# Second maxima of two cross attentions in two pieces, sums before values, and three weight products moved, in an eight-core decoder kernel

## What was changed

The first row block's maxima stay one reduction. The second block's are split: bank 0 of four (step `mx.1`) ahead of the first block's shifted query, and the other three banks (`mx.2`) behind it. In B the query projection of row block 1 goes ahead of the scores of block 0, and the prior of block 1 moves to another bank. The products `cent` times `d_wqkv` (`W.c1`) go from the middle of stage C to a place ahead of B's first query projection; the product with `d_woT` stays there as `W.c3`. The sums of all pieces come ahead of the values of the last ones in E, and of each row block in B. The zero matmuls are placed anew. All exponentials are taken by head row across four banks. Lines of tables only are left out of the diff.

```diff
-    A.y.0 A.yt.0 A.y.1 A.yt.1 W.c0 B.k B.pri.0 B.spr.0 W.b0 B.q.0 B.spr.1 B.pri.1 B.s1.0 B.q.1 B.s1.1 B.sh.0 B.s2.0 B.sh.1 B.s2.1
-    B.den.0 B.pv.0 B.den.1 B.yp.0 B.yt.0 B.y.0 B.pv.1 C.lg.0 C.s.0 B.yp.1 B.yt.1 B.y.1 C.g.0 C.lg.1 C.u.0 C.g.1 W.c1 C.u.1 C.s.1 C.ths.0 C.g.2 C.zs.0 C.th.0 C.u.2 C.g.3 C.z.0 C.th.1 C.u.3 C.ths.1 C.z.1 C.th.2 D.tqk.0 C.zs.1 C.th.3 C.z.2 D.kv.0 D.s1.0 C.z.3 D.u D.tqk.1 D.s1.1 D.kv.1 D.s1.2 D.s1.3 D.o.0 D.o.2 D.o.3 E.k D.av E.v D.prev busy.3.2 D.y
-    busy.3.4 W.b1 E.spr E.q.0 E.q.1 E.pri E.s1.0 E.s1.1 E.sh.0 E.s2.0 E.sh.1 E.s2.1 E.pv.0 E.pv.1 E.pv.2 E.pv.3 E.yp E.y
+    A.y.0 A.yt.0 A.y.1 A.yt.1 W.c0 B.k B.pri.0 B.spr.0 W.b0 W.c1 B.q.0 B.spr.1 B.pri.1 B.q.1 B.s1.0 B.s1.1 B.sh.0 busy.3.2 B.s2.0 busy.4.2 B.sh.1 busy.7.3 B.s2.1
+    B.den.0 B.den.1 B.pv.0 B.pv.1 B.den.2 B.den.3 B.yp.0 B.yt.0 B.y.0 B.pv.2 B.pv.3 C.lg.0 C.s.0 B.yp.1 B.yt.1 B.y.1 C.g.0 C.lg.1 C.u.0 C.g.1 W.c3 C.u.1 C.s.1 C.ths.0 C.g.2 C.zs.0 C.th.0 C.u.2 C.g.3 C.z.0 C.th.1 C.u.3 C.ths.1 C.z.1 C.th.2 D.tqk.0 C.zs.1 C.th.3 C.z.2 D.kv.0 D.s1.0 C.z.3 D.u D.tqk.1 D.s1.1 D.kv.1 D.s1.2 D.s1.3 D.o.0 D.o.2 D.o.3 E.k D.av E.v D.prev busy.3.2 D.y busy.3.4 W.b1 E.spr E.q.0 E.q.1 E.pri E.s1.0 E.s1.1 E.sh.0 busy.3.3 E.s2.0 busy.4.2 E.sh.1 busy.7.3 E.s2.1 E.den.0 E.pv.0 E.den.1 E.pv.1 E.den.2 E.den.3 E.pv.2 E.pv.3 E.yp E.y
...
-    A.xc A.kz A.vs A.exp.0 A.exp.1 A.exp.2 A.cw A.pT.0 A.pT.1 A.pT.2 A.oT.0 A.oT.1 B.vs W.c0 B.pri.0 B.kz.0 W.b0 B.kz.1 B.pri.1
-    B.qz.1 B.exp.0 B.exp.1 B.exp.2 B.exp.3 C.pl.0 C.ths.0 C.th.0 C.th.1 W.c1 C.pl.1 C.hTs.0 S.silu C.hT.0 C.ths.1 C.th.2 C.hT.1 C.th.3 C.hTs.1
+    A.xc A.kz A.vs A.exp.0 A.exp.1 A.exp.2 A.cw A.pT.0 A.pT.1 A.pT.2 A.oT.0 A.oT.1 B.vs W.c0 B.pri.0 B.kz.0 W.b0 B.kz.1 W.c1 B.qz.1 B.pri.1 B.exp.0 B.exp.1 B.exp.2 B.exp.3 C.pl.0 C.ths.0 C.th.0 C.th.1 W.c3 C.pl.1 C.hTs.0 S.silu C.hT.0 C.ths.1 C.th.2 C.hT.1 C.th.3 C.hTs.1
...
-    B.stats.0 B.aggr.0 B.x.0 B.stats.1 B.aggr.1 B.xn.0 B.x.1 B.xn.1 B.qz.0 B.mx.0 B.q2.0 B.mx.1 B.q2.1
+    B.stats.0 B.aggr.0 B.x.0 B.stats.1 B.aggr.1 B.xn.0 B.x.1 B.xn.1 B.qz.0 B.mx.0 B.mx.1 B.q2.0 B.mx.2 B.q2.1
...
-    D.norm E.stats E.aggr E.xn E.qz.0 E.qz.1 E.mx.0 E.cl.0 E.q2.0 E.mx.1 E.cl.1 E.q2.1
+    D.norm E.stats E.aggr E.xn E.qz.0 E.qz.1 E.mx.0 E.cl.0 E.mx.1 E.q2.0 E.mx.2 E.cl.1 E.q2.1
...
             def w_c1():
                 pe.wait_ge(sem("wD_in"), 16)
+                mm(ps[:, 2, 0:384], cent, W["d_wqkv"], start=True, stop=True).then_inc(sem("W.c1m"), 1)
+
+            def w_c3():
                 pe.wait_ge(sem("B.rden"), due("B.rden", 2))
-                mm(ps[:, 2, 0:384], cent, W["d_wqkv"], start=True, stop=True)
-                mm(ps[:, 2, 384:512], W["d_woT"], cent, start=True, stop=True).then_inc(sem("W.c1m"), 1)
+                mm(ps[:, 2, 0:P], W["d_woT"], cent, start=True, stop=True).then_inc(sem("W.c3m"), 1)
...
             def b_prior(t):
                 pe.wait_ge(sem("B.x"), due("B.x", t + 1))
-                mm(ps[:, (5, 7)[t], 256:384], xs["B"][:, t], ident, start=True, stop=False, skip_group_check=True)
-                bias_rows((5, 7)[t], "b", 1, 256).then_inc(sem("B.prim"), 1)
+                if t == 1:
+                    pe.wait_ge(sem("B.xn"), due("B.xn", 1))
+                mm(ps[:, (5, 4)[t], 256:384], xs["B"][:, t], ident, start=True, stop=False, skip_group_check=True)
+                bias_rows((5, 4)[t], "b", 1, 256).then_inc(sem("B.prim"), 1)
 
             def b_queries(t):
                 pe.wait_ge(sem("B.xn"), due("B.xn", t + 1))
-                pe.wait_ge(sem("B.pri"), due("B.pri", t + 1))
+                if t == 0:
+                    pe.wait_ge(sem("B.pri"), due("B.pri", 1))
                 for r in range(2):
                     last = mm(ps[:, (5, 7)[t], r * P:(r + 1) * P], W["b_wq"][:, r * P:(r + 1) * P], xn["B"][:, t], start=True, stop=True)
                 last.then_inc(sem("B.q"), 1)
...
                 if t == 0:
                     pe.wait_ge(sem("B.kz"), due("B.kz", 2))
                     pe.wait_ge(sem("B.vs"), due("B.vs", 1))
+                    pe.wait_ge(sem("W.c1"), 1)
                     pe.wait_ge(sem("W.b"), 1)
+                else:
+                    pe.wait_ge(sem("B.pri"), due("B.pri", 2))
                 for r in range(2):
                     for g in range(G):
                         last = mm(ps[:, 4 * t + g, r * SEQ:(r + 1) * SEQ], qB[rows(g), t, r, :], kB[rows(g), r, :],
                                   start=(r == 0), stop=(t == 0 and r == 1), skip_group_check=True)
+                last.then_inc(sem("B.s1"), 1)
                 if t == 1:
-                    last = add_zeros(7, 1)
-                last.then_inc(sem("B.s1"), 1)
+                    add_zeros(7, 5).then_inc(sem("B.z1"), 1)
 
             def b_shift(t):
-                pe.wait_ge(sem("B.mx"), due("B.mx", t + 1))
+                pe.wait_ge(sem("B.mx"), due("B.mx", (1, 3)[t]))
                 for r in range(2):
                     last = mm(ps[:, 4 * t, r * P:(r + 1) * P], nmB[:, t, r, :], ident, start=True, stop=True)
                 last.then_inc(sem("B.sh"), 1)
...
                 last.then_inc(sem("B.s2"), 1)
-                if t == 0:
-                    add_zeros(3, 4).then_inc(sem("B.z2"), 1)
...
-            def b_part(t, bank, name, stationary):
-                for r in range(2):
-                    pe.wait_ge(sem("B.p"), due("B.p", 2 * t + (2 if t == 0 else r + 1)))
-                    last = cross_part(bank, lambda kt, g: stationary(r, kt, g),
-                                      lambda kt, g: exps(t, r, kt, g), r == 0, r == 1)
-                last.then_inc(sem(name), 1)
-
-            def exps(t, r, kt, g):
-                at = ((g % 2) * 512 + r * SEQ if t == 0 else g * SEQ) + kt * P
-                return pB[:, t, g // 2 if t == 0 else r, at:at + P]
-
-            def b_sums(t):
-                if t == 0:
+            def exps(s, k, kt, g):
+
+                return (pB if s == "B" else pE)[:, k // 2, k % 2, g * SEQ + kt * P:g * SEQ + (kt + 1) * P]
+
+            def b_sums(k):
+                t, r = divmod(k, 2)
+                if k == 0:
                     pe.wait_ge(sem("onesB"), due("onesB", 2))
-                b_part(t, (1, 2)[t], "B.den", lambda r, kt, g: ones["B"][:, r, :])
-
-            def b_values(t):
-                b_part(t, (0, 3)[t], "B.o", lambda r, kt, g: v_st["B"][:, kt, 2 * g + r, :])
+                pe.wait_ge(sem("B.p"), due("B.p", max(2, k + 1)))
+                last = cross_part((1, 2)[t], lambda kt, g: ones["B"][:, r, :], lambda kt, g: exps("B", k, kt, g), r == 0, r == 1)
+                if r:
+                    last.then_inc(sem("B.den"), 1)
+
+            def b_values(k):
+                t, r = divmod(k, 2)
+                last = cross_part((0, 3)[t], lambda kt, g: v_st["B"][:, kt, 2 * g + r, :], lambda kt, g: exps("B", k, kt, g), r == 0, r == 1)
+                if r:
+                    last.then_inc(sem("B.o"), 1)
...
                 if t == 0:
-                    pe.wait_ge(sem("W.c1"), 1)
+                    pe.wait_ge(sem("W.c3"), 1)
...
                     for g in range(G):
                         last = mm(ps[:, 4 * r + g, ab * SEQ:(ab + 1) * SEQ], qE[rows(g), r, :], kE[rows(g), r, ab, :],
                                   start=(ab == 0), stop=(r == 0 and ab == 1), skip_group_check=True)
+                last.then_inc(sem("E.s1"), 1)
                 if r == 1:
-                    last = add_zeros(7, 5)
-                last.then_inc(sem("E.s1"), 1)
+                    add_zeros(7, 7).then_inc(sem("E.z1"), 1)
 
             def e_shift(r):
                 pe.wait_ge(sem("E.cl"), due("E.cl", r + 1))
@@ -746,25 +750,20 @@
                             last = mm(ps[:, 4 * r + g, (2 * ab + kt) * P:(2 * ab + kt + 1) * P], kE[rows(g), r, ab, kt * P:(kt + 1) * P],
                                       q2E[rows(g), r, :], start=(ab == 0 and kt == 0), stop=False, skip_group_check=True)
                 last.then_inc(sem("E.s2"), 1)
-                if r == 0:
-                    add_zeros(3, 4).then_inc(sem("E.z2"), 1)
-
-            def e_values(k):
+
+            def e_sums(k):
                 if k == 0:
                     pe.wait_ge(sem("onesE"), due("onesE", 4))
                     pe.wait_ge(sem("E.p"), due("E.p", 2))
                 pe.wait_ge(sem("E.pc"), max(2, k + 1))
-                r, ab = divmod(k, 2)
-
-                def moving(kt, g):
-                    at = ((g % 2) * 512 + ab * SEQ if r == 0 else g * SEQ) + kt * P
-                    return pE[:, r, g // 2 if r == 0 else ab, at:at + P]
-
-                den = cross_part(1, lambda kt, g: ones["E"][:, k, :], moving, k == 0, k == 3)
-                o = cross_part(0, lambda kt, g: v_st["E"][:, kt, 4 * g + k, :], moving, k == 0, k == 3)
+                last = cross_part(1, lambda kt, g: ones["E"][:, k, :], lambda kt, g: exps("E", k, kt, g), k == 0, k == 3)
                 if k == 3:
-                    den.then_inc(sem("E.den"), 1)
```

(58 more changed lines are left out.)

## The program it belongs to

```python
def _L0_xattn_ref(x, y, Wq, bq, Wk, bk, Wv, bv, Wo, bo):
    ...
    scores = jnp.einsum('bhqd,bhkd->bhqk', q, k) / math.sqrt(D_HEAD)
    attn = jax.nn.softmax(scores, axis=-1)
    out = jnp.einsum('bhqk,bhkd->bhqd', attn, v)
    ...
    return out @ Wo.T + bo

def _L1_xattn_ref(query, key_value, Wq, bq, Wk, bk, Wv, bv, Wo, bo):
    ...
    attn = jnp.einsum('bhqd,bhkd->bhqk', q, k) * scale
    attn = jnp.clip(attn, -CLAMP, CLAMP)
    attn = jax.nn.softmax(attn, axis=-1)
    ...
```

## The kernel as it stood

| what | value |
|---|---|
| time, median of 3 runs (lowest, highest) | 96.06 us (95.27, 98.02) |
| time of the profiled execution | 96.21 us |
| its span on the slowest core (core 3) | 94.4 us |
| spans of cores 0, 1, 2, 3 and 6, mean granted TensorE clock 0.982 | 93.8 to 94.4 us |
| spans of cores 4, 5 and 7, mean granted clock 1.0 | 92.6 to 93.0 us |
| TensorE busy | 82.7 us (88%) |
| VectorE busy | 51.2 us (54%) |
| ScalarE busy | 34.3 us (36%) |
| chain that ended last: TensorE, VectorE | 68%, 17% |

### One profiled run, no edit

One profiled execution on the slowest core, in us unless ns is written; L12 is line 12 of the kernel. 1 busy time (PEld: TensorE's weight loads), 2 busy tenths in 40 slices (PEclk: granted clock), 3 DMA queues, 4 the chain that ended last, 5 costly groups with the idle time before them and its releaser, 6 DMA issues.

```text
span 94.4 us, 2227 instructions; the slowest of 8 cores (92.6 to 94.4 us)
## 1 busy us (share of the span) xinstructions
PE 82.7 (88%) x904; PEld 62.1 (66%) x904; DVE 51.2 (54%) x149; ACT 34.3 (36%) x78; POOL 15.3 (16%) x42
## 2 busy tenths in 40 slices
PE   4987889996779999999999999999797879859990
PEld 1347688974639886565799779785672559657460
DVE  2203715239660779886264698483247974648600
ACT  5112743412085305477534100049210358008221
POOL 5050004800000042411302065002200000020000
PEclk9999999999999999999999999999999999995799
DMA  2668999891000000000000000000000000000000
GB/s 22 231 130 194 323 301 285 285 376 41 0 0 7 0 10 0 0 0 3 0 0 0 0 7 0 7 0 0 0 0 0 0 7 0 7 0 3 0 0 28
DMA packets 1706, 5.35 MB, mean 57 GB/s; under 512 B 192, under 2 KB 960, under 8 KB 1568
## 3 DMA queue, kind: packets, MB, share of 16 engines
q1 hardware_dynamic: 1552, 5.02, 18.1%
q10 hardware_dynamic: 144, 0.20, 0.6%
HBM read 5.15 MB, written 0.07 MB: 55 GB/s over the span
## 4 chain that ended last, share of the span: by engine, by line
PE 68%; DVE 17%; issue 4%; DMA 4%; ACT 2%; POOL 2%; DVEq 0%; ACTq 0%; POOLq 0%
PE ps L514 8%; DVE nmE L1261 5%; PE ps L612 4%; DMA in_sb<-in_dram 4%; PE ps L583 4%; PE ps L575 4%; PE ps L660 3%; PE ps L344 3%; PE ps L785 3%; PE ps L674 3%; DVE nmB L1083 2%; PE ps L488 2%; PE ps L600 2%; PE ps L477 1%; PE ps L497 1%
## 5 line engine op out<-in xcount | busy, mean ns | idle before, releaser
L344 PE MATMUL ps<-idle_in 128*128 128x512 bf16 x23 | 7.9, 485 | 1.2 <-DVE idle_in L1307 1.2
L989 ACT ACTIVATE pB<-ps 128x1024 f32<-128x1024 f32 x4 | 4.0, 1024 | 6.8 <-PE ps L746 6.8
L905 ACT ACTIVATE pB<-ps 128x1024 f32<-128x1024 f32 x4 | 4.0, 1023 | 5.1 <-PE ps L505 5.1
L344 PEld LDWEIGHTS ps<-idle_in 128*128 128x128 bf16 x23 | 2.7, 119 | 4.2 <-issue 2.2
L1206 DVE TENSOR_TENSOR scm<-ps,cm 128x1024 f32<-128x1024 f32 x4 | 4.8, 1220 | 1.0 <-PE ps L660 1.0
L1261 DVE TENSOR_REDUCE nmE<-ps 128x8 f32<-128x2048 f32 x2 | 4.6, 2287 | 1.4 <-PE ps L731 1.4
L1083 DVE TENSOR_REDUCE nmB<-ps 128x8 f32<-128x2048 f32 x2 | 4.6, 2288 | 1.3 <-PE ps L488 1.3
L660 PE MATMUL ps<-qd,km 32*128 32x128 f32 x64 | 4.6, 282 | 0.0
L612 PEld LDWEIGHTS ps<-hT,wC_sb 128*128 128x128 f32 x32 | 4.0, 192 | 0.6 <-issue 0.5
L1160 DVE TENSOR_TENSOR uc<-ps,cwC 128x512 f32<-128x512 f32 x4 | 2.8, 690 | 3.0 <-PE ps L583 3.0
L612 PE MATMUL ps<-hT,wC_sb 128*128 128x128 f32 x32 | 4.3, 278 | 0.0
(11 more groups left out here) (322 smaller groups left out, 199.9 us busy)
## 6 DMA issues: line engine op xcount, KB each, us to landing
wC_sb<-wC_dram SPq DMA_DIRECT2D x1, 1744.0 KB, 11.0
wF_sb<-wF_dram SPq DMA_DIRECT2D x1, 772.0 KB, 14.1
wD_sb<-wD_dram SPq DMA_DIRECT2D x1, 641.0 KB, 12.7
ctx_sb<-ctx_dram SPq DMA_DIRECT2D x1, 384.0 KB, 5.3
wD_sb<-wD_dram SPq DMA_DIRECT2D x1, 320.0 KB, 6.3
wB_sb<-wB_dram SPq DMA_DIRECT2D x1, 263.0 KB, 5.8
wA_sb<-wA_dram SPq DMA_DIRECT2D x1, 198.5 KB, 3.7
in_sb<-in_dram ACTq DMA_DIRECT2D x1, 192.0 KB, 3.7
```

The lines of the kernel that those rows point to most:

```text
L344: mm(ps[:, bank, :], idle_in[:, 0:P], idle_in[:, :], start=True, stop=True)
L905: A(o, i, ACT.Exp, scale=SCALE_B).then_inc(sem("B.p"), 1)
L989: A(o, i, ACT.Exp, scale=SCALE_E).then_inc(sem("E.p"), 1)
```

## On the chip

Change in run time: -1.8%.

| what | before | after |
|---|---|---|
| median of 10 runs (lowest, highest) | 97.37 us (95.27, 98.08) | 93.98 us (93.72, 97.04) |
| ratio after to before, 95% interval | | 0.9823 [0.9758, 0.9887] |
| profiled execution: slowest core's span | 94.4 us | 93.5 us |
| spans of the cores whose clock stayed at 1.0 | 92.6 to 93.0 us (3 cores) | 91.3 to 92.0 us (7 cores) |

The ratio leaves out disturbed executions of either kernel, which the medians hold. The kernel became faster; whether by more than 2% the interval doesn't say.

A forecast was written before the change was run, and what follows sets the result against it. Bound: a chain of alternating VectorE maxima and TensorE, in stage C TensorE alone. Savings of 0.4 (weights), 0.3 (stage E) and 0.3 us (clock), B even, sum to 1.0 us: from 96.06 to 95.1 us, range 94.0 to 96.4 us.

The forecast's parts named there:

- its terms for the chain: Retention's weights 0.4 us saved, stage B even, stage E 0.3 us saved.
- The 384-column product that prepares the retention's weights: Leaves stage C's chain, 0.65 us; some 0.25 us comes back in B, as TensorE has little to spare: net 0.4 us saved.
- Stage B: First maxima later behind the 0.71 us projection, 0.7 us charged; filled VectorE wait and earlier shift return 0.7 us: even.
- Stage E: Second reduction, 2.28 us, shrinks to three quarters behind the query, 0.57 us; zero matmuls take back about 0.25: 0.3 us saved.
- Sums before values: In E almost nothing, as the last sums still wait for the last clipped exponentials; in B nothing.
- The clock, the step that failed: Last values under E's reciprocal shorten TensorE's pause before the last experts; about 1.2 us if the clock holds, a quarter counted, 0.3.
- The zero matmuls at the shifts: In E, three ahead of the second exponential scores outlast the 0.3 us query addition and take back about 0.25 us.
- The bad case: Later first maxima cost 1.0 us in B, C saves nothing, the clock falls in a second place for 1.2 us: about 97.5 us.

## Review

### Why the prediction was right in its direction and too small

The time was forecast at 95.1 us, 1.0 us below the 96.06 us that three runs of the kernel before had given; ten runs gave 97.37 us. Measured were 93.98 us in the median, just below the range's end at 94.0 us, and a ratio of 0.9823 [0.9758, 0.9887], 1.8% less against the forecast 1.0%. The kernel is faster for two reasons. First, the chain from the first normalised tokens to the output copy is 1.00 us shorter on every core with a steady clock, 82.65 us against 83.65 us; the split of the second maxima carries it, since with them in one piece the chain was 83.73 us. Second, the granted clock no longer falls to half during the last experts, which had cost 1.31 us on five of eight cores of the profiled execution (84.97 against 83.66 us). The order of sums and values in stage E does that: with the values put back between the sums two of eight profiled cores fell there again, and 13 of 32 cores over all executions had a fall against 3 of 96, at the same chain; with this order as the only edit to the kernel before none of eight fell there.

Their sum, 2.3 us, lies between what the ratio gives (0.0177 of 96.06 us, 1.7 us) and the 3.4 us between the medians. The metric takes the slowest of eight cores, so one core with a fall sets it, and in the medians the clock's part is the larger: the slowest core of the kernel before had a span of 95.4 us or more in 21 of 26 executions, where a steady core had at most 93.0 us in the profiled one. That the forecast's 1.0 us equals the chain's 1.00 us is luck: its terms for the chain came to 0.7 us, and 0.3 us stood for the clock.

Point by point:

- The 384-column product that prepares the retention's weights, moved from stage C to a place ahead of stage B's first query projection: forecast 0.4 us saved. TensorE's 0.65 us did leave stage C whole. The price ahead of B was 0.37 us and not 0.25 us, so 0.29 us were left: with the product put back alone the chain was 82.94 us.
- Stage B, with the second query projection ahead of the first scores and the second maxima split: forecast even. The projection cost 0.31 us (the first scores went from 12.75 to 13.06 us behind the first normalised tokens, with the weights at their old place), not the 0.7 us that were charged; from the first scores to the first sums B became 0.61 us shorter (9.52 to 8.91 us), for which 0.7 us were counted. This term was mis-sized: B brought 0.30 us. The error was to charge the projection's whole length, though TensorE's weight load ahead of the first scores had waited 0.30 us for VectorE's query (core 7), and the projection now fills that wait.
- Stage E, forecast 0.3 us saved, 0.33 us measured (from the first maxima to the reciprocal 11.38 to 11.05 us). Its parts hold too: the split, counted at 0.57 us, gives 0.53 us there, and without the zero matmuls, counted at 0.25 us, E was 0.20 us shorter.
- What a split reduction saves. VectorE's reduction took 0.69 and 1.75 us in two pieces and 2.28 us in one, so the split adds 0.16 us of work. What it buys is place: a piece of 0.69 us goes into a wait that is there anyway. The Trainium skill's page "VectorE: DVE Perf Modes", section "The perf-mode tier table", has tensor_reduce in its plain mode only, so a piece runs in no faster mode than the whole; the traces agree, with 2.44 us for the two pieces.
- Sums before values, forecast to give almost nothing in the chain: right, 82.65 us either way.
- The clock, the step that failed. The forecast named the mechanism, the last values under the reciprocal and a shorter pause ahead of the last experts, and a price of about 1.2 us, but weighed it with a quarter, 0.3 us. In the profiled executions the six kernels that form E's last sums ahead of its last values have no fall in the last experts on any of 48 cores, the two with values between have 7 on 16. With this order as the only edit to the kernel before, the median went from 97.57 to 96.35 us. The term should have stood whole.
- The zero matmuls at the shifts were judged only by their cost. It is 0.25 us of chain, but with all fifteen left out the clock fell in E's second scores on one profiled core, 29 of 80 cores had a fall, and the time was 96.18 us.
- The bad case, with a fall of the clock in a second place, was put at 97.5 us; its terms as named (1.0 us in B, nothing saved in C, 1.2 us of clock, E's 0.3 us kept) make 98.0 us. None of the eight profiled cores of the kernel after fell in a changed stage; where two of its three falls over all executions lay is not recorded.

What TensorE did ahead of a fall: in the last experts it was busy for 1.38 of 2 us, with pauses of 0.62 and 0.72 us and little between them, and then the granted clock went from 2.4 to 1.2 GHz; with the first pause at 0.18 to 0.20 us (1.82 of 2 us busy on core 7 of the kernel after) it stayed on all 48 cores. But on 9 of the 16 cores with the long pause it stayed too. Windows of the kernel before, core 3 with the fall and below it core 7 without (stretch; us; busy time and count of PE, PEld, DVE, ACT and POOL; granted clock; DMA share and GB/s), show the same stretch, 1.38 of 2 us busy, ahead of a clock of 0.50 and of 1.00:

```profile
81.50:83.50 2.00, 1.38 (x19) 0.88 (x10) 1.31 (x3) 0.00 (x0) 0.00 (x0) 1.00 0.04 8
85.50:87.50 2.00, 2.00 (x7) 1.53 (x6) 1.57 (x7) 1.97 (x5) 0.00 (x0) 0.50 0.02 4
```

```profile
81.00:83.00 2.00, 1.38 (x18) 0.86 (x10) 1.32 (x3) 0.00 (x0) 0.00 (x0) 1.00 0.03 8
85.00:87.00 2.00, 2.00 (x12) 1.41 (x11) 1.60 (x8) 1.97 (x5) 0.00 (x0) 1.00 0.01 4
```

The Trainium skill's page "TensorE: Matmul & The Clock Gate", section "A second HAM failure mode: psum-queue depth-cycling", tells of another kernel in which short idle times between groups of matmuls make the clock swing between its two levels. The trace agrees for the 7 cores that fell behind the pauses of 0.62 and 0.72 us.

So the long pause goes ahead of every fall in the last experts but does not settle it. Why the fall takes some cores and spares others, with the same order of work on all, no run here shows. Nor is it shown where the second fall lies on those cores of the kernel before whose mean clock was 0.964 (24 of 208, with spans of 95.6 to 96.1 us): their executions weren't recorded by instruction. With sums first as the only edit none of 32 cores had such a clock. Two remainders of the chain stay unexplained. The split's 1.08 us and the weights' 0.29 us less the zero matmuls' 0.25 us would make 1.12 us, 0.12 us more than measured; the early second projection, the exponentials by head row and the order of sums and values in B were never run apart. And 0.10 us of the gain came behind E's reciprocal (9.29 to 9.19 us), where the order of sums and values gives nothing: 9.29 us with that order as the only edit, 9.19 us with the values put back.

### What to carry to other kernels

When a metric takes the slowest of several cores, read the granted clock of each core first: here a fall took nearly one core in two (97 of 208), and each of the 26 executions had at least two, so a change that prevents it is worth its whole price, not the price times its share. Work that must be done anyway, such as the last values, is best put where an engine would wait for another one: that held the clock here at no cost in the chain. Zero matmuls put into such waits cost 0.25 us of chain, and were worth it only in the kernel where the trace showed a fall without them. A long reduction ahead of a short dependent step can be cut so that a piece fills the wait for that step, and what it saves is the wait, not the reduction: 1.08 us of chain here, in two stages.

### What was not expected of the hardware

In each of the eight profiled executions the chain repeats within 0.03 us on all cores with a steady clock; nearly all spread between these cores comes from the start, where the first normalised tokens came 6.02 to 7.35 us after the first instruction. On some cores the clock also falls in stage A, at a price of about 1.5 us (core 0 of the kernel after: 84.11 against 82.65 us). There TensorE had waited for its input ahead of it. Timeline of TensorE on that core:

```profile
4.77 0.70 PE L352 MATMUL ps<-in_sb 128*128 128x256 f32 x2 [0.33 <-DMA in_sb<-in_dram]
6.29 0.68 PE L358 MATMUL ps<-in_sb,rsA 128*128 128x128 f32 x4 [0.82 <-POOL rsA L266]
7.65 1.19 PE L368 MATMUL ps<-xnA,wA_sb 128*128 128x256 f32 x2 [0.68 <-DVE xnA L1033]
```

On core 7 the products of the last row took 0.67 us. Such falls showed on six cores, in the profiled executions of the kernel after and of four of the six experiments, and in none on the kernel before's. A later arrival of the first normalised tokens doesn't tell these cores apart: it was 6.78 to 7.29 us with the fall, within the spread without. TensorE's wait in the middle row was 0.81 to 0.83 us on all six and at most 0.76 us on the others; that it is the cause no run shows.

The record of the clock doesn't hold every slow stretch. On cores 0 and 5 of the kernel without the zero matmuls at the shifts the three groups of products above took 1.22, 1.19 and 1.19 us, the longer time from the first group on, and the chain took 84.45 us against 82.40 us, beside a mean recorded clock of 1.000. The kernel after, too, has two cores with spans of 94.7 and 95.2 us at a recorded 1.000. So the counts of falls are lower bounds.
